# Flamingo-gated layer stack on one core: block-quantised feed-forward that reads its step counts as 16-bit halves

### What is the reference?

```python
def mx_quant(x):                       # BLOCK = 32, BITS = 8
    amax = jnp.max(jnp.abs(xb), axis=-1, keepdims=True)
    shared_exp = jnp.floor(jnp.log2(jnp.where(amax > 0, amax, 1.0)))
    scale = jnp.exp2(shared_exp - (BITS - 2))
    q = jnp.clip(jnp.round(xb / scale), -2.0 ** (BITS - 1), 2.0 ** (BITS - 1) - 1) * scale
...
x = bf16_round(inputs); residual = bf16_round(inputs)
h = mx_layernorm(x, ln_w, ln_b)
h = mx_linear(h, W1, b1)               # 256 -> 1024
h = mx_gelu(h)
h = mx_linear(h, W2, b2)               # 1024 -> 256
return bf16_round(residual + h)
```

### What does the change do?

`mx_scales` and `mx_round` give way, for the activations of stage 5, to two new helpers. Row 2 of the scales now holds one step instead of 127. The lowering is left out: a raised number's low 16 bits, read as a signed integer, are its count of steps, so that one `scalar_tensor_tensor` takes every second int16 of the raised tile, limits it to 127 and multiplies it by the step. In the input part it takes the place of L1174 and L1169, in the hidden loop that of GpSimd's L2327 and VectorE's L1169. The residual addition L2333 moves from GpSimd to VectorE, in front of L2496. GpSimd has nothing left in the loop, and one semaphore is gone.

```diff
+        def mx_unit_scales(v, src, am):
...
+            v.link(nc.vector.tensor_scalar(am[:, 2, 0:n], am[:, 0, 0:n], 2.0 ** -100, 1 / 64, ALU.max, ALU.mult))
+
+        def mx_from_steps(dst, raised, am, s_done):
+
+            n = raised.shape[1]
+            steps = raised.bitcast(I16).rearrange("p n (k two) -> p n k two", two=2)[:, :, :, 0]
+            nc.vector.scalar_tensor_tensor(dst, steps, 127.0, mx_wide(am, 2, n), ALU.min, ALU.mult).then_inc(s_done, 1)
@@ GpSimd
-                    def lower_hidden(t):
-                        pool.wait_ge(s_ra, t + 1)
-                        w = blocks(tmp2[:, t % 2, :])
-                        nc.gpsimd.tensor_tensor(w, w, mx_wide(am2[:, t % 2], 1, FF // BLK), ALU.subtract).then_inc(s_rs, 1)
-
-                    def add_first(t):
-                        pool.wait_ge(s_y2b, t + 1)
-                        if t >= 2:
-                            pool.wait_ge(s_x, t - 1)
-                        nc.gpsimd.tensor_tensor(z[:, t % 2, :], y2[:, t % 2, :], rb[:, t, :], ALU.add).then_inc(s_z, 1)
-
-                    for i in range(NT + 3):
-                        if i < NT:
-                            lower_hidden(i)
-                        if i >= 3:
-                            add_first(i - 3)
@@ VectorE
-                        mx_scales(v, blocks(hbv[:, i]), am[:, i])
-                        mx_round(v, blocks(hbv[:, i]), blocks(q1v[:, i]), blocks(tmpv[:, i]), am[:, i], s_q1)
+                        mx_unit_scales(v, blocks(hbv[:, i]), am[:, i])
+                        v.link(nc.vector.tensor_tensor(blocks(tmpv[:, i]), blocks(hbv[:, i]),
+                                                       mx_wide(am[:, i], 1, 2 * D // BLK), ALU.add))
+                        mx_from_steps(blocks(q1v[:, i]), blocks(tmpv[:, i]), am[:, i], s_q1)
@@
-                        mx_scales(v, g, am2[:, t % 2])
+                        mx_unit_scales(v, g, am2[:, t % 2])
@@
                     def limit_hidden(t):
-                        dve.wait_ge(s_rs, t + 1)
+                        dve.wait_ge(s_ra, t + 1)
                         if t >= 2:
                             dve.wait_ge(s_q2P, t - 1)
-                        mx_limit(blocks(q2[:, t % 2, :]), blocks(tmp2[:, t % 2, :]), am2[:, t % 2], s_q2)
+                        mx_from_steps(blocks(q2[:, t % 2, :]), blocks(tmp2[:, t % 2, :]), am2[:, t % 2], s_q2)
 
                     def result(t):
+                        dve.wait_ge(s_y2b, t + 1)
+                        nc.vector.tensor_tensor(z[:, t % 2, :], y2[:, t % 2, :], rb[:, t, :], ALU.add).then_inc(s_z, 1)
                         dve.wait_ge(s_z, t + 1)
```

More of the change, by code:

```diff
@@ L1169, in mx_limit @@
             nc.vector.tensor_tensor(dst, tmp, mx_wide(am, 2, tmp.shape[1]), ALU.min).then_inc(s_done, 1)
-        def mx_round(v, src, dst, tmp, am, s_done):
+        def mx_unit_scales(v, src, am):
             n = src.shape[1]
-            v.link(nc.vector.tensor_tensor(tmp, src, mx_wide(am, 1, n), ALU.add))
-            v.link(nc.vector.tensor_tensor(tmp, tmp, mx_wide(am, 1, n), ALU.subtract))
-            mx_limit(dst, tmp, am, s_done)
+            v.link(nc.vector.tensor_reduce(am[:, 0, 0:n], src, AX.X, ALU.max, apply_absolute_value=True))
+            e = am[:, 0, 0:n].bitcast(I32)
+            v.link(nc.vector.tensor_scalar(e, e, 0x7F800000, None, ALU.bitwise_and))
+            v.mark(nc.vector.tensor_scalar(am[:, 1, 0:n], am[:, 0, 0:n], 2.0 ** -100, ROUND / 64, ALU.max, ALU.mult))
+            v.link(nc.vector.tensor_scalar(am[:, 2, 0:n], am[:, 0, 0:n], 2.0 ** -100, 1 / 64, ALU.max, ALU.mult))
[3 more added lines that the diff above has]
+            nc.vector.scalar_tensor_tensor(dst, steps, 127.0, mx_wide(am, 2, n), ALU.min, ALU.mult).then_inc(s_done, 1)
         s_w5 = ctx.enter_context(nc.semaphore("w5_loaded"))
@@ L2288, in stage5 @@
             (s_var, s_sd, s_nb, s_rb, s_var2, s_sd2, s_b, s_bc, s_v, s_q1, s_q1P, s_q1T, s_y1, s_y1b,
-             s_g1, s_ra, s_rs, s_q2, s_q2P, s_q2T, s_y2, s_y2b, s_z, s_x, s_bpart, s_brow, s_bsplit, s_var6, s_sd6) = (
-                sem("s5_" + n) for n in ("var sd nb rb var2 sd2 b bc v q1 q1P q1T y1 y1b g1 ra rs q2 q2P q2T y2 y2b z x "
+             s_g1, s_ra, s_q2, s_q2P, s_q2T, s_y2, s_y2b, s_z, s_x, s_bpart, s_brow, s_bsplit, s_var6, s_sd6) = (
+                sem("s5_" + n) for n in ("var sd nb rb var2 sd2 b bc v q1 q1P q1T y1 y1b g1 ra q2 q2P q2T y2 y2b z x "
                                          "bpart brow bsplit var6 sd6").split())
```

### Where does the old version spend its time?

The page is one execution under the profiler, slowest core; times in us unless marked ns, Lnnn a source line. Parts: engine busy times, 40 slices in busy tenths (PEclk is TensorE's granted clock), DMA queues, the critical chain, the costliest instruction groups (busy, mean ns, idle before and its releaser), DMA issues. The chain is left out here.

```text
span 848.1 us, 9605 instructions
## 1 busy us (share of the span) xinstructions
PE 635.6 (75%) x2853; PEld 400.2 (47%) x2853; DVE 635.6 (75%) x1317; ACT 361.2 (43%) x616; POOL 203.7 (24%) x204
## 2 busy tenths in 40 slices
PE   5679699999964537699838788888972586629991
PEld 3445355555544426467626445454542133416550
DVE  6898778868859787795556888888858989763444
ACT  4251866555413322455424454655642344533220
POOL 0000004434410000586460010110110065115651
PEclk9889989999987666699958898989986558659996
DMA  9500005656659023257320142424540620022225
GB/s 264 131 0 7 0 25 124 136 113 131 131 135 282 0 83 137 65 136 148 91 66 0 51 98 53 100 58 91 113 87 13 150 56 1 0 68 76 93 76 173
DMA packets 61687, 75.54 MB, mean 89 GB/s; under 512 B 16635, under 2 KB 42115, under 8 KB 60998
## 3 DMA queue, kind: packets, MB, share of 16 engines
q1 hardware_dynamic: 48470, 45.96, 18.9%
q0 software_dynamic: 13168, 28.97, 17.0%
HBM read 47.77 MB, written 10.36 MB: 69 GB/s over the span
## 5 line engine op out<-in xcount | busy, mean ns | idle before, releaser
L568 PE MATMUL ps<-hT,regA 128*128 128x512 f32 x256 | 118.0, 605 | 6.8 <-DVEq L665 6.1
L2067 PE MATMUL ps<-regA,regD 128*34 128x256 f32 x256 | 69.6, 396 | 14.6 <-DVE h L2193 10.7
L568 PEld LDWEIGHTS ps<-hT,regA 128*128 128x128 f32 x256 | 49.3, 194 | 60.2 <-issue 56.1
L581 PE MATMUL ps<-regA,regC 128*128 128x256 f32 x256 | 61.6, 384 | 3.2 <-DVE x L677 1.2
L581 PEld LDWEIGHTS ps<-regA,regC 128*128 128x128 f32 x256 | 47.0, 190 | 24.7 <-DVE regC L706 11.2
L754 POOL TENSOR_TENSOR regB<-regB,W1q 128x512 f32<-128x512 f32 x19 | 24.0, 1265 | 129.4 <-DVEq L696 129.4
L497 ACT ACTIVATE regC<-ps 128x512 f32<-128x512 f32 x32 | 19.0, 597 | 79.2 <-PE ps L568 79.0
L1914 ACT ACTIVATE regA<-ps 128x512 f32<-128x512 f32 x64 | 38.0, 596 | 30.8 <-PE ps L2053 29.9
L1867 POOL DMA_DIRECT2D yssm<-regC x13 | 15.6, 1201 | 136.5 <-DVE regC L2214 120.0
L693 DVE TENSOR_TENSOR_SCAN regB<-regB 128x512 f32<-128x512 f32 x38 | 44.5, 1212 | 4.0 <-DVE regB L686 3.6
L2173 DVE TENSOR_REDUCE regC<-ps 128x4 f32<-128x960 f32 x64 | 40.0, 684 | 8.5 <-PE ps L2017 8.5
(11 more groups left out here) (437 smaller groups left out, 1558.4 us busy)
## 6 DMA issues: line engine op xcount, KB each, us to landing
yssm<-regB POOLq DMA_DIRECT2D x19, 512.0 KB, 5.1
regC<-bc_rows SPq DMA_DIRECT2D x26, 256.0 KB, 3.8
yssm<-regC POOLq DMA_DIRECT2D x13, 512.0 KB, 6.8
W1q<-bc_rows SPq DMA_DIRECT2D x19, 256.0 KB, 3.1
regB<-in_L_w SPq DMA_DIRECT2D x4, 1088.0 KB, 11.8
y_rows<-regA SPq DMA_DIRECT2D x31, 128.0 KB
regB<-in_L_w SPq DMA_DIRECT2D x1, 2176.0 KB, 12.9
regC<-in_L_W SPq DMA_DIRECT2D x2, 1024.0 KB, 9.5
```

The lines of the kernel that those rows point to most:

```text
L568: m = nc.tensor.matmul(ps[:, 2 + 2 * (u % 2) + j, :], w[:, k * 2048 + c * P:k * 2048 + (c + 1) * P], hT[:, k, hf * HALF:(hf + 1) * HALF], ...
L581: m = nc.tensor.matmul(ps[:, t // 2, (t % 2) * D:(t % 2 + 1) * D], itm[:, u % 2, t * P:(t + 1) * P], WDv[:, c // 2, c % 2, :], start=(c == ...
L2067: m = nc.tensor.matmul(ps[0:VW, 6 + j % 2, (n % 2) * S:(n % 2 + 1) * S], vaug[:, 2 * b + kt, hd, :], prob[:, n % 4, kt * S:(kt + 1) * S], ...
```

### How long did it take before?

| | us |
|---|---|
| median of 3 runs | 851.37 (846.55 to 854.11) |
| the profiled execution | 849.97 |
| its span, first to last instruction | 848.1 |
| VectorE busy in the span | 635.6 |
| TensorE busy in the span | 635.6 |
| GpSimd busy in the span | 203.7 |

### What happened to the run time?

Change in run time: -0.84%.

| | before | after |
|---|---|---|
| median of 20 runs each, us | 851.77 (845.23 to 856.23) | 844.62 (837.55 to 858.68) |
| profiled execution, us | 849.97 | 839.64 |
| its span | 848.1 | 837.9 |
| start of stage 5's first statistics | 644.03 | 641.31 |
| first hidden raise | 674.64 | 669.02 |

The ratio is 0.9916 (95% interval 0.9893 to 0.9938), which is 7.2 us (5.3 to 9.1) of 851.77. All ratios in this text count only the executions within 1.5% of the fastest of their kernel, which leaves out seven of e4's twelve and, of e5's seven, the profiled one.

What follows compares the result with a forecast made beforehand. No single bound: VectorE's list in stage 5's input part and at full clock, TensorE's round at low clock. The stage's -5.1 us took the profiled 849.97 to 844.9 and the median 851.37 to 846.3; range 838.5 to 850.8.

Steps and rivals of the forecast that it cites:

- a clock that rises at another tile: Sign of being wrong: in stage 5's loop TensorE's clock rises at a different tile than before; no size given.
- rival (a): Stage 5: TensorE's clock rises a round or more earlier; one round gives -8.3 or -6.5 us, from loop start -13.5; chance 0.2.
- the likeliest case: Whole kernel: clock rises at the same place in the work as before, stage gains 4.2 to 7.3 us; chance 0.56.
- Input part: Stage 5's input part: four L1174 go, int16 read costs 0.05 us more; net 0.68 us a block, 2.7 in all.
- Rival (c): Stage 5: reading every second int16 costs double; from -0.8 us to +2.4 us (853.8); chance 0.05.
- Into the loop: Start of the hidden loop: earlier `up` and no held mask bring the first transposes from 682.40 to 679.3, -3.1 us.
- Low-clock phase: Hidden loop at low clock: TensorE's round stays 7.28 us, so the gain stays 3.1 us however light VectorE is.
- Full-clock phase: Hidden loop at full clock: VectorE's round falls from 6.11 to 4.96 us, 1.15 less; TensorE's stays at 4.62.
- Tail and clock: End of stage 5: -6.0 us if the clock stays high, -4.2 if it falls; middle taken, -5.1 us.
- Behind the stage: After stage 5: nothing changed, but the clock's rise in stage 7 can move, 1 to 2 us either way.
- Rival (d): Whole change gives nothing, VectorE being hidden behind TensorE everywhere; chance 0.19 together with a clock rising late or never.

Runs made afterwards that it cites:

- e4: The changed kernel plus one GpSimd subtraction of 128x1024 f32 per tile that nobody waits for; ratio to before 0.9911 over five executions, stage 82.54 us.
- e5: The changed kernel plus 88 extra TensorE products in the input part, their result unread; ratio interval 0.9807 to 0.9863.
- e2: The kernel before with only stage 5's input part reading step counts, the hidden loop unchanged; ratio 0.9939, stage 80.32 us.
- e12: The changed kernel with the input part lowering and limiting as before, so only the hidden loop is changed; ratio 0.9984, stage 82.42 us.
- e7: The changed kernel with the second map's output kept in f32, giving the residual addition one f32 operand; 842.72 us in one execution.
- e1: The changed kernel with the residual addition back on GpSimd; ratio to before 0.9889, median 843.37 us, stage 77.56 us.
- e11: The changed kernel plus two extra TensorE products per tile in the hidden loop, none in the input part; stage 0.9 us shorter than the change's.
- e6: The kernel before plus 96 extra TensorE products in the input part, their result unread; it gained nothing.
- e9: The kernel before plus 96 extra TensorE products in the input part and two per tile in the hidden loop; stage 84.38 us.
- e3: The changed kernel with VectorE subtracting and limiting in the hidden loop instead of reading step counts, GpSimd idle; ratio 0.9999, stage 85.30 us.

### Why was the prediction right, and where its size was off?

Forecast 846.3 us (-5.1), measured 844.62, a ratio worth 7.2 us; direction and range (838.5 to 850.8) held. The parts on VectorE and GpSimd held as told; that on the clock did not. The prediction named "a clock that rises at another tile" as a sign of being wrong, and that sign came. The range held because it took in rival (a), and that the median fell in the likeliest case, 844 to 847.5, is in part luck. By its steps:

1. *Input part.* -2.7 us forecast, -2.90 measured. L229's row was the right neighbour for the int16 read: 692 and 1218 ns, no doubling. I had added 0.05 a block for nothing. Rival (c) is out.
2. *Into the loop.* First transposes 3.1 us earlier forecast, 38.37 - 35.14 = 3.23 measured; e2, where the mask stays held, has 2.89.
3. *Low-clock phase.* Right: 42.42 - 35.14 = 7.28 us, unchanged, and e12 shows the loop's gain fully hidden there up to tile 3.
4. *Full-clock phase.* VectorE's round 4.96 forecast, 4.77 measured. Two terms were too large, from start to start: the addition, 0.43 against 0.32 (its record 0.28), and the last operation, 0.48 against 0.40. e7 shows that the f32 operand of the row that I took for the addition (L1650) was the difference there. That the long time of L2496 goes with GpSimd's work was right: 0.48 us in all eight rounds, and e4 shows the holding by itself, on the addition. The masks L1157 of two more tiles were held too before (0.52 and 0.46 us), which the prediction didn't count; the low clock hid that.
5. *Tail and clock.* This is the larger part of the miss. I took the rise at the same place in the work and averaged over staying and falling. It rose one tile earlier and fell one tile later, my rival (a) in its mildest form, for which I had -6.5 us, against -7.97 measured. Of these, 3.23 us are there at the first transposes. 2.62 more have arisen by tile 3's, in rounds that run at the full clock after the change, wholly or in part, and at the low one before. The last 2.12 arise behind them, where VectorE's shorter round counts. (a) should have had the greater chance: the change in both its profiles, e1, e2, e7 and e11, which all start the loop 2.9 us earlier, have the rise at tile 2's transposes; before, e6 and e9, which don't, have it at tile 3's, and e12 at tile 4's. But e3 and e4, with the earlier start and a slower VectorE, have none, and why the clock rises where it does is not settled by these runs.
6. *Behind the stage.* +0.5 us, within the 1 to 2 that I allowed.

Rival (d), nothing gained, is out for the change as a whole; for the loop taken alone (e12, interval 0.9948 to 1.002) it can't be excluded by the times, and the stage's 1.97 us is all that speaks against it.

### What carries over to other kernels?

Judge an off-loaded operation not only by whether someone waits for it: e4's cost VectorE 1.7 us a round with nobody waiting, and whether that shows in the time depends on which engine is the bound at that moment. An arithmetic trick that makes the helper engine's work unnecessary was worth having; moving the same work onto the busy engine (e3) was not. And when two engines are near a tie, ask which one is the bound at either level of TensorE's clock: a gain on VectorE was hidden where TensorE's round was 7.28 us and paid where it was 4.62, so that it pays to look at how the clock enters the loop before judging the edit.

### What was not expected?

- Products whose result nobody reads, on TensorE in its idle input part and two a tile in the loop, take 6.1 us off a stage that has the lighter VectorE list (76.42 to 70.32) and nothing off the one that has not (84.39 to 84.38).
- An all-bf16 addition of 128x256 takes 284 ns on VectorE, with one f32 operand 418. The Trainium skill's "VectorE: DVE Perf Modes" (the perf-mode tier table) has the first at the double pace. The prediction's estimate of 0.29 us by that page was the better number, and the trace now agrees.
- GpSimd's additions of 128x256, meant as relief, came back as 0.41 us of holding in each of the rounds of tiles 5 and 6, where they met VectorE's (e1).
- Two executions of one program differed by 5.5 us at the end of the first stage alone.
